# A graph network's embedding stage: passes of 128 contraction rows, copied out by two engines from separate banks, stored four tiles at a time

### What is the reference?

```python
# one layer-0 linear map: s = first 64 features, v = 32 vectors of 3; attr scales each node
sc_s, sc_v = _lin(s_in, v_in, W_sc_s, W_sc_v, node_attr)
f_s,  f_v  = _lin(s_in, v_in, W1_s,  W1_v,  node_attr)
xs, xv = f_s[edge_src], f_v[edge_src]          # gather a row of 160 for each edge
w = silu(edge_scalars @ fcW1 / sqrt(8)) @ fcW2 / sqrt(64)
edge_feat = ...                                 # products of w, xs, xv, edge_attr
agg = segment_sum(edge_feat, edge_dst, n)
# then a second linear map, layer norm, and layer 1, which gathers from the new rows in the same way
```

### What was edited?

`x_t` is loaded whole: the first 128 features in six loads of eight tiles and one of the last tile, the last 32 features of four tiles stacked on 128 partitions. The map of those 32 features becomes a block-diagonal 128x256 matrix, so that one matmul serves four tiles. The 48 tiles run as 12 batches of four (tiles b, 12+b, 24+b, 36+b); the last tile goes first, alone. A batch fills three banks: two tiles for ScalarE, two for VectorE, and the vector components of all four for VectorE; the banks are doubled. SyncE stores each batch's four tiles. The loads of `y` and `src`, the clearing of `total0` and VectorE's preparations stand at other places.

```diff
-XT_RING = 3
-assert NG * G == NT and NG % XT_RING == 1
+QUADS = P // MUL1
+BATCHES = (NT - 1) // QUADS
+GROUP_BATCHES = 2
+XT_GROUPS = BATCHES // GROUP_BATCHES
+SPLIT_AFTER = 4
+assert NG * G == NT and BATCHES * QUADS == NT - 1 and XT_GROUPS * GROUP_BATCHES == BATCHES
...
-        xt_a = sb("xt_a", [P, XT_RING, G * P])
-        xt_b = sb("xt_b", [MUL1, XT_RING, G * P])
+        xt_a = sb("xt_a", [P, NT, P])
+        xt_b = sb("xt_b", [P, BATCHES + 1, P])
         embed_a = sb("embed_a", [P, 2, P])
-        embed_b = sb("embed_b", [MUL1, 2, MUL1])
+        embed_b = sb("embed_b", [P, QUADS, 2 * MUL1])
...
-        banks = ctx.enter_context(nc.psum_tensor("embed_banks", [P, G, 512], F32))
+        banks = ctx.enter_context(nc.psum_tensor("embed_banks", [P, 8, 512], F32))
...
+        def front_bank(b):
+            return banks[:, b % 2 * 3, :].rearrange("p (t a f) -> p t a f", t=2, a=2)
+
+        def back_bank(b):
+            return banks[:, b % 2 * 3 + 1, :].rearrange("p (t a f) -> p t a f", t=2, a=2)
+
+        def vector_bank(b):
+            return banks[:, b % 2 * 3 + 2, 0:QUADS * 2 * MUL1].rearrange("p (q a u) -> p q a u", q=QUADS, a=2)
+
+        def tiles_of(b, lo, hi):
+            return slice(lo * BATCHES + b, (hi - 1) * BATCHES + b + 1, BATCHES)
+
+        last_bank = banks[:, 6, 0:2 * D]
...
             sp.dma_start(embed_a[:], io["embed_a"]).then_inc(embed_in, 16)
-            sp.dma_start(embed_b[:], io["embed_b"]).then_inc(embed_in, 16)
-            load_columns(0)
-            sp.dma_start(keep["attr"][:], io["attr"]).then_inc(attr_in, 16)
-            load_columns(1)
-            load_columns(2)
+            sp.dma_start(xt_a[:, NT - 1, :], io["x_t"][0:P, (NT - 1) * P:NT * P]).then_inc(last_in, 16)
+            for g in range(XT_GROUPS):
+                cols = slice(g * GROUP_BATCHES, (g + 1) * GROUP_BATCHES)
+                sp.dma_start(xt_a[:, 0:NT - 1, :].rearrange("p (q j) m -> p q j m", q=QUADS)[:, :, cols, :],
+                             io["x_t"][0:P, 0:(NT - 1) * P].rearrange("p (q j m) -> p q j m", q=QUADS, m=P)[
+                                 :, :, cols, :]).then_inc(xt_in[g], 16)
+            for i in range(2):
+                sp.dma_start(raw[:, i * SUB:(i + 1) * SUB], io["radial"][i]).then_inc(raw_in, 16)
             for name, place in weights:
                 sp.dma_start(place[:], io[name]).then_inc(weights_in, 16)
-            for i in range(2):
-                sp.dma_start(raw[:, i * SUB:(i + 1) * SUB], io["radial"][i]).then_inc(raw_in, 16)
-            for g in range(XT_RING, NG):
-                sp.wait_ge(embedded, (g - XT_RING + 1) * G)
-                load_columns(g)
-            sp.wait_ge(split, 1)
-            for i in range(2):
-                for b in range(3):
-                    store_parts(sp, keep, i, b, parts[:, :, i * SUB:(i + 1) * SUB], parts_stored)
+            table = keep["src_table"].rearrange("(t p) f -> p t f", p=P)
+            sp.wait_ge(last_rows_out, 2)
+            sp.dma_start(table[:, NT - 1, :], keep["rows"][:, NT - 1, :]).then_inc(rows_stored, 16)
+            for b in range(BATCHES):
+                tiles = tiles_of(b, 0, QUADS)
+                sp.wait_ge(front_rows_out, 2 * b + 2)
+                sp.wait_ge(back_rows_out, 2 * b + 2)
+                sp.dma_start(table[:, tiles, :], keep["rows"][:, tiles, :]).then_inc(rows_stored, 16)
+                if b == SPLIT_AFTER:
+                    sp.wait_ge(split, 1)
+                    for i in range(2):
+                        for part in range(3):
+                            store_parts(sp, keep, i, part, parts[:, :, i * SUB:(i + 1) * SUB], parts_stored)
+            sp.dma_start(keep["y"][:, 0:TILES // 2, :], io["y"][:, 0:TILES // 2, :]).then_inc(keep["y_in"], 16)
             sp.wait_ge(zeros_made, 1)
-            clear(0)
-            sp.wait_ge(rows_stored, 16 * NG)
-            for k in range(1, EARLY):
+            for k in range(EARLY):
                 clear(k)
             sp.dma_start(keep["y"][:, TILES // 2:, :], io["y"][:, TILES // 2:, :]).then_inc(keep["y_in"], 16)
+            sp.wait_ge(rows_stored, 16 * (BATCHES + 1))
             sp.wait_ge(parts_stored, 32 * 3)
...
         @block.tensor
         def _(pe):
+            last = (NT - 1) * P
             pe.wait_ge(embed_scaled, 2)
-
-            def embed_group(g, i, h):
-                pe.wait_ge(xt_in[h], i * 32 + 32)
-                for t in range(G):
-                    pe.wait_ge(self_out, g * G + (t + 1))
-                    out = banks[:, t, 0:2 * D].rearrange("p (a f) -> p a f", a=2)
-                    cols = slice(t * P, t * P + P)
-                    pe.matmul(out[:, :, 0:P], xt_a[:, h, cols], embed_a[:], start=True, stop=True)
-                    pe.matmul(out[:, :, P:], xt_b[:, h, cols], embed_b[:], start=True, stop=True).then_inc(embedded, 1)
-
-            with pe.Fori(0, NG // XT_RING) as i:
-                for h in range(XT_RING):
-                    embed_group(i * XT_RING + h, i, h)
-            embed_group(NG - 1, NG // XT_RING, 0)
+            pe.wait_ge(last_in, 32)
+            pe.matmul(last_bank[:, 0:2 * P], xt_a[:, NT - 1, :], embed_a[:].rearrange("p a f -> p (a f)"),
+                      start=True, stop=True)
+            pe.matmul(last_bank[:, 2 * P:], xt_b[0:MUL1, BATCHES, :], embed_b[0:MUL1, 0, :],
+                      start=True, stop=True).then_inc(last_embedded, 1)
+            pe.wait_ge(xt_b_in, 16 * QUADS)
+            for b in range(BATCHES):
+                pe.wait_ge(xt_in[b // GROUP_BATCHES], 16)
+                for t in range(2):
+                    if t == 0 and b >= 2:
+                        pe.wait_ge(front_out, b - 1)
+                    mm = pe.matmul(front_bank(b)[:, t, :, :], xt_a[:, t * BATCHES + b, :], embed_a[:],
+                                   start=True, stop=True)
+                mm.then_inc(front_embedded, 1)
+                for t in range(2):
+                    if t == 0 and b >= 2:
+                        pe.wait_ge(back_out, b - 1)
+                    pe.matmul(back_bank(b)[:, t, :, :], xt_a[:, (2 + t) * BATCHES + b, :], embed_a[:],
+                              start=True, stop=True)
+                pe.matmul(vector_bank(b).rearrange("p q a u -> p (q a u)"), xt_b[:, b, :],
+                          embed_b[:].rearrange("p q u -> p (q u)"),
+                          start=True, stop=True).then_inc(back_embedded, 1)
...
+            act.dma_start(keep["attr"][:], io["attr"]).then_inc(attr_in, 16)
+            act.dma_start(xt_b[0:MUL1, BATCHES, :], io["x_t"][P:D, (NT - 1) * P:NT * P]).then_inc(last_in, 16)
+            for q in range(QUADS):
+                act.dma_start(xt_b[q * MUL1:(q + 1) * MUL1, 0:BATCHES, :],
+                              io["x_t"][P:D, q * (BATCHES * P):(q + 1) * (BATCHES * P)].rearrange(
+                                  "u (j m) -> u j m", m=P)).then_inc(xt_b_in, 16)
             act.wait_ge(zeros_made, 1)
 
             nc.scalar.activation(warm[:], keep["zeros"][:, 0:1], ACT.Copy)
             act.wait_ge(attr_in, 16)
-            with act.Fori(0, NG) as g:
-                for t in range(G):
-                    n = g * G + t
-                    act.wait_ge(embedded, n + 1)
-                    nc.scalar.activation(keep["rows"][:, bass.ds(n, 1), :].rearrange("p t f -> p (t f)"),
-                                         banks[:, t, 0:D], ACT.Copy, scale=keep["attr"][:, bass.ds(n, 1)]
-                                         ).then_inc(rows_out, 1)
-                act.wait_ge(rows_out, g * G + G)
-                act.dma_start(keep["src_table"].rearrange("(t p) f -> p t f", p=P)[:, bass.ds(g * G, G), :],
-                              keep["rows"][:, bass.ds(g * G, G), :]).then_inc(rows_stored, 16)
-            act.wait_ge(rows_stored, 16 * NG)
+
+            def scaled(place, bank, n):
+                return nc.scalar.activation(place, bank, ACT.Copy, scale=keep["attr"][:, n:n + 1])
+
+            n = NT - 1
+            act.wait_ge(last_embedded, 1)
+            scaled(keep["rows"][:, n, 0:P], last_bank[:, 0:P], n).then_inc(last_rows_out, 1)
+            scaled(keep["rows"][:, n, P:D], last_bank[:, 2 * P:2 * P + MUL1], n).then_inc(last_rows_out, 1)
+            scaled(keep["sc"][:, n, 0:P], last_bank[:, P:2 * P], n)
+            scaled(keep["sc"][:, n, P:D], last_bank[:, 2 * P + MUL1:], n)
+            for b in range(BATCHES):
+                act.wait_ge(front_embedded, b + 1)
+                for t in range(2):
+                    n = t * BATCHES + b
+                    scaled(keep["rows"][:, n, 0:P], front_bank(b)[:, t, 0, :], n).then_inc(front_rows_out, 1)
+                for t in range(2):
+                    n = t * BATCHES + b
+                    last = scaled(keep["sc"][:, n, 0:P], front_bank(b)[:, t, 1, :], n)
+                last.then_inc(front_out, 1)
...
-            def take_self(groups):
-                with dve.Fori(*groups) as g:
-                    for t in range(G):
```

(82 more changed lines are left out.)

### Where does the old version spend its time?

One profiled execution on the slowest core, in us unless ns is written; L12 is line 12 of the kernel. 1 busy time (PEld: TensorE's weight loads), 2 busy tenths in 40 slices (PEclk: granted clock), 3 DMA queues, 4 the chain that ended last, 5 costly groups with the idle time before them and its releaser, 6 DMA issues. The chain is left out here.

```text
span 4159.2 us, 60185 instructions
## 1 busy us (share of the span) xinstructions
PE 2688.4 (65%) x11254; PEld 2086.6 (50%) x11367; DVE 1898.9 (46%) x4943; ACT 311.0 (7%) x777; POOL 2988.7 (72%) x3136
## 2 busy tenths in 40 slices
PE   8678788778788888887824555545545445455455
PEld 4455555555555555555524444444444444444444
DVE  3566666666666666666752222222222222222222
ACT  2011011010010001000130000000000000000000
POOL 0777777777777777777717777777777777777775
PEclk9999889998988888889956666666666666666666
DMA  5666555555555555555423333333333333333333
GB/s 161 192 188 183 167 139 133 135 133 131 133 136 131 136 133 135 133 131 132 130 60 89 95 95 92 95 93 95 95 92 95 92 95 96 92 95 96 92 97 80
DMA packets 440365, 491.28 MB, mean 118 GB/s; under 512 B 140032, under 2 KB 360768, under 8 KB 440064
## 3 DMA queue, kind: packets, MB, share of 16 engines
q0 software_dynamic: 150672, 260.45, 26.6%
q1 hardware_dynamic: 164240, 136.26, 11.0%
q10 hardware_dynamic: 125408, 94.14, 7.3%
HBM read 376.19 MB, written 114.37 MB: 118 GB/s over the span
## 5 line engine op out<-in xcount | busy, mean ns | idle before, releaser
L486 POOL DMA_INDIRECT gathered<-x_table,edge_src x1563 | 1489.0, 953 | 570.4 <-issue 476.3
L486 POOL DMA_INDIRECT gathered<-src_table,edge_src x1563 | 1496.0, 957 | 531.0 <-issue 468.7
L597 PE MATMUL window<-gathered,spread 128*128 128x160 f32 x3150 | 874.3, 466 | 1029.7 <-DMA gathered<-x_table,edge_src 985.1
L597 PEld LDWEIGHTS window<-gathered,spread 128*128 128x128 f32 x3150 | 794.3, 319 | 1101.2 <-issue 1027.6
L597 PE MATMUL window<-product,spread 128*128 128x320 f32 x3150 | 1064.8, 498 | 148.2 <-DVE slab L808 130.2
L597 PEld LDWEIGHTS window<-product,spread 128*128 128x128 f32 x3150 | 689.8, 222 | 436.1 <-issue 253.4
L802 DVE TENSOR_TENSOR slab<-window,slab 128x160 f32<-128x160 f32 x225 | 73.1, 325 | 1274.5 <-PE window L597 1267.6
L582 PE MATMUL w_banks<-fc,hidden 64*128 64x192 f32 x3136 | 419.5, 361 | 257.0 <-DVE spread L787 214.5
L765 DVE TENSOR_TENSOR product<-w_banks,gathered 128x256 f32<-128x256 f32 (+1 forms) x896 | 341.2, 381 | 366.0 <-DMA gathered<-src_table,edge_src 327.6
L770 DVE TENSOR_TENSOR product<-w_banks,gathered 128x192 f32<-128x192 f32 x1568 | 486.9, 345 | 0.0
L582 PEld LDWEIGHTS w_banks<-fc,hidden 64*128 64x128 f32 x3136 | 295.5, 192 | 362.5 <-DVE spread L787 272.6
(11 more groups left out here) (108 smaller groups left out, 739.1 us busy)
## 6 DMA issues: line engine op xcount, KB each, us to landing
slab<-total SPq DMA_DIRECT2D x452, 80.0 KB, 2.0
total<-slab SPq DMA_DIRECT2D x450, 80.0 KB
sums<-total SPq DMA_DIRECT2D x98, 320.0 KB, 3.4
radial<-radial_parts ACTq DMA_DIRECT2D x224, 128.0 KB
radial_parts<-parts ACTq DMA_DIRECT2D x165, 168.0 KB
gathered<-src_table,edge_src POOLq DMA_INDIRECT x1563
gathered<-x_table,edge_src POOLq DMA_INDIRECT x1563
total<-zeros ACTq DMA_DIRECT2D x55, 320.0 KB
```

What stands on the lines that cost most here:

```text
L486: pool.indirect_dma_start(gathered[0:rows, h, k, :], None, table, bass.IndirectOffsetOnAxis(keep["src"][0:rows, t:t + 1], axis=0),).then_i ...
L597: mm = pe.matmul(window[:, 0:width], spread[:, h % 2, k, :], product[:, h % 2, k, :] if weighted else gathered[:, h, k, :], start=(k == 0) ...
```

### How long did it take before?

| | |
|---|---|
| time, median of 3 runs | 4154.89 us (4151.92 to 4155.69) |
| profiled execution, its own time / its span | 4161.38 us / 4159.2 us |
| busy: TensorE, VectorE, ScalarE, GpSimd | 2688.4, 1898.9, 311.0, 2988.7 us |
| gathers of layer 0, of layer 1 | 1496.0 us and 1489.0 us busy, 1563 each |
| idle time of GpSimd before them | 531.0 us and 570.4 us, of which 468.7 and 476.3 issue |
| embedding: first matmul, last matmul's start | 10.78 us, 96.72 us |
| VectorE product of two tensors, 128x256 (some 128x128), mean | 381 ns |
| ScalarE copy of 128x160 in the embedding | 0.39 us |
| VectorE's 128x160 copy in the embedding | 0.38 us |
| granted TensorE clock, 0 to 140 us | 1.00 (the 2.4 GHz level) |
| mean granted clock of the span | 0.771 |

### What was predicted before the run?

It took GpSimd's gathers to bound the kernel from the first gather on, and TensorE's embedding before it. About 41 us saved less 3 us at the end gave 4155 - 38 = 4117 us, range 4100 to 4142.

### Did it help?

Change in run time: -1.3%.

The changed kernel takes 4098.6 us (median of 4 runs, 4096.94 to 4099.15) against 4154.03 us for the kernel before (4 runs, 4151.92 to 4155.69): ratio 0.9866, 95% interval 0.9849 to 0.9883, 55.4 us less. The predicted 4117 had the direction; its range, 4100 to 4142, ended 1.4 us short.

The account below looks back on a forecast made before the run.

Parts of the forecast that it names:

- Every microsecond taken from the embedding comes off the time.: Whole kernel: TensorE's embedding stands ahead of the first gather at 103.42 us, GpSimd's gathers bind afterwards, so embedding savings count fully.
- The narrow matmul is what breaks the stream.: Embedding on TensorE: uniform matmuls should run faster than the old pace, which would save only 16 us.
- 0.22 to 0.29 us per record of 256 columns, 2.2 to 2.9 us per batch, 28 to 37 us for the stage: Embedding on TensorE: pace scaled from uniform 320-column matmuls at 0.37, then 0.28 us per record.
- With VectorE's preparations, some 15 us, in between, I take 45 us.: Embedding stage: VectorE's preparations counted on top of TensorE's 28 to 37 us; stage 45 us, about 41 saved.
- The end costs 3 us back.: Embedding's end: VectorE's four copies and weight preparations follow the last matmul; `y` and the clearing crowd the last store; 3 us.
- The lag of the first products is covered by the ring.: Edge stage's start: it may lag behind more loads, but the ring of 28 gathers (35 us) covers that.

### Why was the prediction right in direction and short in size?

The main cause of the 55.4 us: the old embedding followed every 128-row matmul with a 32-row one, and that kept TensorE at 1.77 us per tile; the change makes all but one of the matmuls 128 rows deep, and TensorE goes to 2.16 us per four tiles. With nothing but the narrow matmul padded to 128 rows in the old kernel, the time fell by 47.5 us, from 4162.84 to 4115.35; with nothing but 32-row matmuls put back behind each wide one in the new kernel, it was 4163.66 us, the old time on that chip. The alternation cost in two ways: a gap of 0.48 us per tile, and the slow pace, that of TensorE's 1.2 GHz level, which the old embedding never left (it ended at 97.4 us, and the trace's first interval at the 2.4 GHz level begins at 128.8); streams of 128-row matmuls left it within 6 us and then took 0.66 us per tile in place of 1.28. By the start of the first gather the 52.1 us part as follows: 45.5 for the rows alone (103.42 us, and 57.95 in the padded old kernel), 5.6 for one block-diagonal pass per batch in place of four 128-row passes of 64 columns (the new kernel with four such passes starts its gathers at 56.91 us, and with the one at 51.36), and the remaining 1.0 for separate banks, copies by two engines, loads, stores by four and the moved preparations together. That last 1.0 is a balance: the padded old kernel starts its matmuls 2.1 us earlier (12.17 us against 14.23 in the new kernel with four 128-row passes) and lost some 3 us at its end, where its last store took 6.2 us to land and not 3.1.

The claims, one by one:

- "Every microsecond taken from the embedding comes off the time." Right: the first gather moved 52.1 us and the median 55.4; idle time of GpSimd behind the first gather stayed at 476 us. The 3.3 us between the two I can't assign; the busy time of the same gathers differed by 10 us between single executions (2974.7 and 2984.3 us).
- "The narrow matmul is what breaks the stream." Right, and shown from both sides as above. The runs add that it is the change of rows: with four 32-row matmuls in a row, two changes per batch and not eight, a batch took 2.95 us against 7.06. At one and the same pace, 0.43 us per wide record, a tile took 1.28 us with 128 rows throughout and 1.76 with alternating rows, so a pair of changes cost 0.48 us. The weight loads show where it goes: behind a 128-row matmul the load for another of 128 rows started 0.42 us ahead of its matmul, while the load for a 32-row one started together with its matmul. By the Trainium skill, "TensorE: Matmul & The Clock Gate", section "The mechanism", a weight load is pulled ahead of running matmuls where it goes to rows that don't conflict or to the background buffer. The 0.42 us agrees with that; why the load isn't pulled ahead at a change of rows no run here shows.
- "0.22 to 0.29 us per record of 256 columns, 2.2 to 2.9 us per batch, 28 to 37 us for the stage", scaled from uniform matmuls of 320 columns in the edge stage. Right for the stage: 0.216 us per record, 2.16 us per batch, and 31.1 us from first to last matmul (14.0 to 45.2 us). The upper figure was luck: its source, 0.37 us per record, is the mean of fourteen records within which the pace doubled, 0.53 us at first and then 0.28, so the slow pace for 256 columns is 0.43 us and not 0.29. The first batch took 4.15 us, and only because the slow pace ended with it does the stage lie in the range.
- "With VectorE's preparations, some 15 us, in between, I take 45 us." This is the step that failed, by 14 us. It added work of another engine to TensorE's time although the banks are double: TensorE could run two batches ahead, and waited 1.0 us in all for VectorE. VectorE was busy 21.90 of 31.20 us from 14.0 to 45.2 us, copies and preparations together, so it had the room. The stage was 31.1 us.
- "The end costs 3 us back." It cost 0.2: from the last matmul's end to the first gather 6.2 us against 6.0. VectorE's weight preparations now stand there and end at 50.36 us, 1.0 us ahead of the first gather, but the last store's landing and the leaving of the stage filled that time before as well. The last store wasn't crowded: it took 2.7 us to land (3.1 before), and the load of `y` and the clearing were issued behind it, from 46.31 us on.
- Left out: the start. The first matmul came 3.2 us later, at 14.02 us, since VectorE scales the block-diagonal map only when its four blocks have landed (at 13.68 us), behind the large loads.
- "The lag of the first products is covered by the ring." Right: the first product came 20.5 us behind the first gather (16.1 before), and the gathers went on at 0.30 us of issue between them.

In sum 14 + 3 - 3 = 14 us too late for the first gather, expected near 65 us and measured at 51.4. With the 15 us left out the forecast would have been 4102. The prediction's own figures gave VectorE 12 x 1.5 + 15 = 33 us of work beside TensorE's 28 to 37: with double banks the larger of the two sums stands, not their total, so the doubtful term could err to one side only.

### What carries over to other kernels?

Where TensorE looks fully busy, compare the time from record to record with that of the same number of columns elsewhere in the same kernel; a matmul of few rows between full ones may be worth padding with zeros, grouping or packing before anything else is rebuilt. When an engine's work runs beside another's through double buffers, take the larger of the two sums and a lag, not their total. Before crediting a restructuring that changes rows, banks, copies and stores together, try the cheapest single part in the old kernel: here padding the data and the map of one matmul with zeros gave 47.5 us, and the whole change 55.4. And before reading a granted clock, look where the trace's first clock interval begins: ahead of it a view can print full speed over a stage at half pace.

### What did the runs show of the hardware?

- TensorE's two paces are its two clock levels, though the views print 1.00 over both. In the changed kernel the trace's first clock interval, at 1.00 (the 2.4 GHz level), begins at 19.6 us, and the spacing goes from 0.43 to 0.216 us per record of 256 columns with the batch that starts at 19.94 us, 5.9 us behind the first matmul. In the kernel before, the first interval begins at 128.8 us. Eleven microseconds earlier, where the view prints 1.00, it took 2.92 us for fourteen records of 192 columns; the changed kernel took 2.92 us for the same group at a granted clock of 0.50 (the 1.2 GHz level) and 1.56 us at 1.00.
- TensorE can be 100% busy by its records for over 80 us and stay at the slow pace. It did in both embeddings with alternating 128-row and 32-row matmuls, whose first clock interval began at 128.8 and 135.1 us; with 128 rows throughout, or with the 32-row matmuls in groups of four, the pace rose within 6 us of the first matmul. The Trainium skill, "TensorE: Matmul & The Clock Gate", section "What's actually happening", has the default state throttled to 1.2 GHz and released by activity; the factor of two and the slow start agree with that. Whether the gaps behind the changes of rows are what held the pace down, or something else that they bring, no run here tells apart.
- More arithmetic took less time: 128 rows in place of 32, three quarters of them zeros, took a tile from 1.77 to 0.65 us.
- At the slow pace a record of 64 columns took 0.305 us where 32-row matmuls alternate with 128-row ones, and 0.16 us with 128 rows throughout. At the fast pace four 32-row matmuls in a row took 0.13 us per record, with the cost of the two changes in it, and 128-row ones 0.085.
